# Sandwich block on eight cores: five narrower passes over the feed-forward weights instead of four, the normalisation chain in three steps, and half of the weighted scores added on VectorE

### Which function is being tuned?

```python
def attn(x, Wqkv, bqkv, Wout, bout):          # C=32 heads, K=64, per token
    xc = x.reshape(N, Ls, 32, 64)
    qkv = einsum('nlck,cki->nlci', xc, Wqkv) + bqkv
    q, k, v = split(qkv, 3, axis=-1)
    scores = einsum('nlcd,nled->nldce', q, k) / 64 ** 0.5   # 32 x 32 for each of 64 channels
    a = softmax(scores, axis=-1)
    ctx = einsum('nldcm,nlcd->nldm', a, v).transpose(0, 1, 3, 2)
    return (einsum('nlck,ko->nlco', ctx, Wout) + bout).reshape(N, Ls, 2048)

def ffn(x, w_gate, w_up, w_down):              # 2048 -> 8192 -> 2048
    return (silu(x @ w_gate.T) * (x @ w_up.T)) @ w_down.T

x = x + layernorm(attn(layernorm(x), ...))
x = x + layernorm(ffn(layernorm(x), ...))      # layernorm without scale and shift
```

### Which lines change?

Windows are no longer 512 tokens wide: five windows of 3, 3, 3, 4 and 3 chunks (384 or 512 columns) replace four of 4, so the weights are streamed five times (960 tiles instead of 768). The first piece stands in step 51 instead of 70; from there 1.8 pieces are put into each of 160 steps (three windows of 384), then 2 in each step. `NZ` goes from 66 to 51. The chain behind a chunk stands in steps 1 to 3 of the next chunk instead of 2 to 6, with each shift directly behind that step's scores, and the input normalisation of the next chunk moves from steps 0 and 1 to 5 and 6. From step 51, in steps 8 to 15 of each chunk, VectorE adds the two halves of the weighted scores (128x2048 each), and TensorE contracts the sum: four matmuls instead of eight. Of the 96 copies of weight tiles to bfloat16, 78 are issued ahead of the first weight tile and 18 between the tiles after. Every operation of the feed-forward part gets the width of its window; its other lines change alike and are left out here.

```diff
-NW = TOK // W
+WCH = (3, 3, 3, 4, 3)
+NW = len(WCH)
+C0 = [sum(WCH[:w]) for w in range(NW)]
...
-FFN0 = 70
-NSTEP = FFN0 + 64 * NW
+FFN0 = 51
 NE = 4
-NZ = 66
+NZ = 51
 NX = 4
 NR = 4
 NCAST = 8
+NCOPY = 96
+AHEAD = 78
+
+
+def pairs_added(n):
+
+    return sum(m >= FFN0 and m % 16 >= 8 for m in range(n))
+
+
+def first_piece(g):
+
+    s = max(g - FFN0, 0)
+    return min(9 * s // 5 if s < 160 else 288 + 2 * (s - 160), 96 * NW)
+
+
+NSTEP = FFN0 + 160 + (96 * NW - 288) // 2
+STEP_OF = [g for g in range(NSTEP) for _ in range(first_piece(g), first_piece(g + 1))]
+WSTEP = [STEP_OF[96 * w] for w in range(NW)] + [NSTEP]
...
-    s = g - FFN0
-    if s < 0 or s >= 64 * NW:
-        return []
-    w, r = divmod(s, 64)
-    return [(w, a) for a in range(3 * r // 2, 3 * (r + 1) // 2)]
+    return [divmod(x, 96) for x in range(first_piece(g), first_piece(g + 1))]
+
+
+def window_step(g):
+
+    w = max(v for v in range(NW) if WSTEP[v] <= g or v == 0)
+    return w, g - WSTEP[w]
...
+def direct(c):
+
+    return c < WCH[0] or c in (12, 15)
...
-            tensor.wait_ge(v_p, n + 1)
+            added = pairs_added(n + 1) > pairs_added(n)
+            if added:
+                tensor.wait_ge(v_pair, pairs_added(n + 1))
+            else:
+                tensor.wait_ge(v_p, n + 1)
+            js = 1 if added else 2
...
-            for j in range(2):
+            for j in range(js):
...
-                            start=(jj == 0 and j == 0), stop=(jj == 7 and j == 1),
+                            start=(jj == 0 and j == 0), stop=(jj == 7 and j == js - 1),
...
-                    mm = tensor.matmul(out=fps[fb + i].ap(),
+                    mm = tensor.matmul(out=fps[fb + i].ap()[:, 0:width(w)],
                                        lhsT=ring_sb[t % NR].ap()[:, ft * 128:(ft + 1) * 128],
-                                       rhs=xn2v[:, :, ft, :],
+                                       rhs=xn2v[:, 0:WCH[w], ft, :],
...
-                if k == 0:
+                if k == 5:
                     in_stats(c + 1)
                 elif 7 <= k < 15:
                     qkv(c + 1, k - 7)
             if 1 <= c <= NC:
-                if k == 2:
+                if k == 1:
                     out_stats(c - 1)
-                elif k == 4:
+                elif k == 2:
...
+            if pairs_added(n + 1) > pairs_added(n):
+                p0, p1 = es(n)[:, 0:2048], es(n)[:, 2048:4096]
+                vector.wait_ge(v_p, n + 1)
+                vector.tensor_add(out=p0, in0=p0, in1=p1).then_inc(v_pair, 1)
...
-            if k == 1 and c + 1 < NC:
+            if k == 2 and 1 <= c <= NC:
+                norm_math(3, c - 1)
+            elif k == 3 and 1 <= c <= NC:
+                norm_math(2, c - 1)
+            elif k == 6 and c + 1 < NC:
                 norm_math(1, c + 1)
-            elif k == 3 and 1 <= c <= NC:
-                norm_math(3, c - 1)
-            elif k == 4 and 1 <= c <= NC:
-                residual(c - 1)
-            elif k == 5 and 1 <= c <= NC:
-                norm_math(2, c - 1)
-            elif k == 6 and 1 <= c <= NC:
-                normed_res(c - 1)
             if g + 1 < NOP:
                 scores(g + 1)
+            if k == 2 and 1 <= c <= NC:
+                norm_shift(3, c - 1)
+                residual(c - 1)
+            elif k == 3 and 1 <= c <= NC:
+                norm_shift(2, c - 1)
+                normed_res(c - 1)
+            elif k == 6 and c + 1 < NC:
+                norm_shift(1, c + 1)
+                normed_in(c + 1)
...
-        x_after = {4: 2, 12: 3, 44: 4, 76: 5}
-        for n in range(96):
+        x_after = {4: 2, 12: 3, 44: 4, 72: 5}
+        for n in range(AHEAD):
...
         for t in range(NR, 192 * NW, 2):
-            if (t + 318) % 48 == 0 and 7 <= (t + 318) // 48 < NC:
-                load_x((t + 318) // 48)
+            if c < NC and STEP_OF[t // 2] >= 16 * (c - 3) + 9:
+                load_x(c)
+                c += 1
             tile(t)
+            n = AHEAD + t // 2 - 2
+            if n < NCOPY:
+                cast(n)
```

More of the change, by code:

```diff
@@ L28, with window_of, width, spilled @@
 NCAST = 8
-def atoms(g):
-    s = g - FFN0
-    if s < 0 or s >= 64 * NW:
-        return []
-    w, r = divmod(s, 64)
-    return [(w, a) for a in range(3 * r // 2, 3 * (r + 1) // 2)]
+NCOPY = 96
[8 more added lines that the diff above has]
+WSTEP = [STEP_OF[96 * w] for w in range(NW)] + [NSTEP]
+def atoms(g):
+    return [divmod(x, 96) for x in range(first_piece(g), first_piece(g + 1))]
+def window_step(g):
+    w = max(v for v in range(NW) if WSTEP[v] <= g or v == 0)
+    return w, g - WSTEP[w]
+def window_of(c):
+    return max(w for w in range(NW) if C0[w] <= c)
+def direct(c):
+    return c < WCH[0] or c in (12, 15)
+def width(w):
+    return 128 * WCH[w]
+def spilled(c):
+    return 16 * (c // NX + 1)
 def piece(a):
@@ L131, in build_program @@
     d_spill = [S_(f"d_spill{i}") for i in range(NX)]
-    d_stage = [S_(f"d_stage{i}") for i in range(3)]
+    d_stage = {c: S_(f"d_stage{c}") for c in range(NC) if not direct(c)}
     d_xn2 = [S_(f"d_xn2{i}") for i in range(3)]
@@ L284, in gate_up @@
                     if h == 0:
-                        if w > 0:
-                            for cl in range(3):
+                        for cl in range(WCH[w]):
+                            if direct(C0[w] + cl):
+                                tensor.wait_ge(v_xn2, 2 * (C0[w] + cl + 1))
+                            else:
                                 tensor.wait_ge(d_xn2[cl], 16 * w)
-                        tensor.wait_ge(v_xn2, 2 * (4 * w + 4))
                     if n >= 2:
@@ L417, in normed_res @@
             if direct(c):
-                xn = xn2v[:, c % 4]
-                if c >= 4:
-                    vector.wait_ge(p_tile, 192 * (c // 4 - 1) + 160)
+                w = window_of(c)
+                xn = xn2v[:, c - C0[w]]
+                if w > 0:
+                    vector.wait_ge(p_tile, 192 * (w - 1) + 160)
             else:
@@ L493, in gated @@
                 vector.wait_ge(p_tile, 192 * w)
-            vector.tensor_mul(out=gated_sb.ap()[:, hs * W:(hs + 1) * W],
-                              in0=m_sb[pb].ap(), in1=fps[fb + 1].ap()).then_inc(v_gated, 1)
+            vector.tensor_mul(out=gated_sb.ap()[:, hs * W:hs * W + wn],
+                              in0=m, in1=fps[fb + 1].ap()[:, 0:wn]).then_inc(v_gated, 1)
         def add_half(w, dt):
-            y = y2_sb.ap()[:, dt * W:(dt + 1) * W]
+            y = y2_sb.ap()[:, dt * W:dt * W + width(w)]
             vector.wait_ge(p_tile, 192 * w + 160 + 2 * dt + 2)
@@ L501, in add_half @@
                 vector.wait_ge(a_y2, 16 * w + 16)
-            vector.tensor_add(out=y, in0=y, in1=fps[dt % 2].ap()).then_inc(v_y2, 1)
+            vector.tensor_add(out=y, in0=y, in1=fps[dt % 2].ap()[:, 0:width(w)]).then_inc(v_y2, 1)
         def out_math(w):
-            n0 = 4 * w
+            n0, wn = 4 * w, width(w)
+            mean, var = mean4_sb.ap()[:, 0:wn], e1_sb.ap()[:, 0:wn]
             vector.wait_ge(p_st4, 16 * w + 16)
-            vector.tensor_scalar_mul(out=mean4_sb.ap(), in0=fps[2].ap(),
+            vector.tensor_scalar_mul(out=mean, in0=fps[2].ap()[:, 0:wn],
@@ L515, in out_math @@
                                         op1=ALU.subtract).then_inc(v_ln4, 1)
         def out_shift(w):
+            wn = width(w)
             vector.wait_ge(a_rs4, 2 * w + 2)
-            vector.tensor_mul(out=b4_sb.ap(), in0=mean4_sb.ap(),
-                              in1=a4_sb.ap()).then_inc(v_ln4, 1)
+            vector.tensor_mul(out=b4_sb.ap()[:, 0:wn], in0=mean4_sb.ap()[:, 0:wn],
+                              in1=a4_sb.ap()[:, 0:wn]).then_inc(v_ln4, 1)
         def final(w, dt):
-            n = 16 * w + dt
@@ L524, in final @@
-            y = y2_sb.ap()[:, dt * W:(dt + 1) * W]
+            n, wn = 16 * w + dt, width(w)
+            y = y2_sb.ap()[:, dt * W:dt * W + wn]
             if dt == 0:
                 vector.wait_ge(v_ln4, 4 * w + 4)
-            vector.tensor_mul(out=y, in0=y, in1=a4_sb.ap()).then_inc(v_fin, 1)
+            vector.tensor_mul(out=y, in0=y, in1=a4_sb.ap()[:, 0:wn]).then_inc(v_fin, 1)
             vector.wait_ge(v_fin, 3 * n + 1)
-            vector.tensor_sub(out=y, in0=y, in1=b4_sb.ap()).then_inc(v_fin, 1)
+            vector.tensor_sub(out=y, in0=y, in1=b4_sb.ap()[:, 0:wn]).then_inc(v_fin, 1)
@@ L533, in final @@
                 vector.wait_ge(d_out, 16 * n)
-            vector.tensor_add(out=outs_sb.ap(), in0=x2s_sb[dt % 2].ap(),
+            vector.tensor_add(out=outs_sb.ap()[:, 0:wn], in0=x2s_sb[dt % 2].ap()[:, 0:wn],
                               in1=y).then_inc(v_fin, 1)
         def last_tile(dt):
-            y = y2_sb.ap()[:, dt * W:(dt + 1) * W]
+            wn = width(NW - 1)
+            y = y2_sb.ap()[:, dt * W:dt * W + wn]
             if dt == 0:
                 vector.wait_ge(v_ln4, 4 * NW)
-                for i in range(4):
+                for i in range(WCH[-1]):
```

(111 more changed lines are left out.)

52 lines of the change are left out of this document (27 added, 25 removed).

### What did one profiled run look like?

One profiled execution on the slowest core, in us unless ns is written; L12 is line 12 of the kernel. 1 busy time (PEld: TensorE's weight loads), 2 busy tenths in 40 slices (PEclk: granted clock), 3 DMA queues, 4 the chain that ended last, 5 costly groups with the idle time before them and its releaser, 6 DMA issues.

```text
span 3631.2 us, 53240 instructions; the slowest of 8 cores (3621.1 to 3631.2 us)
## 1 busy us (share of the span) xinstructions
PE 3282.2 (90%) x18080; PEld 1557.3 (43%) x18080; DVE 2475.0 (68%) x2875; ACT 2014.5 (55%) x2905; POOL 260.4 (7%) x503
## 2 busy tenths in 40 slices
PE   3555558999999999999999999999999999999996
PEld 2333333444444444444444444444444444444442
DVE  4998898886888688886788788986888223101113
ACT  5887786675676556665666556565765122112210
POOL 1110100000000000000000000000000000000000
PEclk8666668999999999999999999999999999999998
DMA  9999954565655656675656657655556579766664
GB/s 125 116 117 114 117 75 108 131 144 136 145 135 140 157 126 158 149 158 134 148 131 142 149 132 169 149 144 140 139 134 162 135 156 188 162 155 151 151 151 139
DMA packets 157129, 509.47 MB, mean 140 GB/s; under 512 B 41792, under 2 KB 41792, under 8 KB 155200
## 3 DMA queue, kind: packets, MB, share of 16 engines
q0 software_dynamic: 60960, 261.68, 48.9%
q1 hardware_dynamic: 60048, 212.40, 15.5%
q10 hardware_dynamic: 35856, 31.99, 2.7%
HBM read 737.77 MB, written 80.22 MB: 225 GB/s over the span
## 4 chain that ended last, share of the span: by engine, by line
PE 76%; DVE 9%; issue 7%; ACT 6%; DMA 1%; DVEq 0%; ACTq 0%; POOLq 0%
PE fps L302 43%; PE fps L323 25%; PE acc L248 5%; DVE es_sb L439 2%; ACT es_sb L692 2%; DVE zs_sb L449 2%; ACT k_sb L675 1%; PE mps L183 1%; PE mps L229 1%; PE mps L178 1%; DVE es_sb L478 1%; DVE zs_sb L455 1%; ACT q_sb L675 1%; DMA ring_sb<-wgH 1%; ACT v_sb L675 1%
## 5 line engine op out<-in xcount | busy, mean ns | idle before, releaser
L302 PE MATMUL fps<-xn_sb,ring_sb 128*128 128x512 bf16 x8192 | 1809.9, 381 | 10.5 <-DVE e_sb L513 5.6
L302 PEld LDWEIGHTS fps<-xn_sb,ring_sb 128*128 128x128 bf16 x8192 | 791.2, 98 | 1007.2 <-issue 85.9
L692 ACT ACTIVATE es_sb<-es_sb 128x4096 bf16<-128x4096 bf16 x256 | 927.2, 3622 | 333.0 <-DVE es_sb L439 325.5
L323 PE MATMUL fps<-gated_sb,ring_sb 128*128 128x512 bf16 x4096 | 900.8, 379 | 0.0
L323 PEld LDWEIGHTS fps<-gated_sb,ring_sb 128*128 128x128 bf16 x4096 | 395.6, 98 | 490.4 <-issue 23.1
L478 DVE TENSOR_TENSOR es_sb<-es_sb,u_sb 128x4096 bf16<-128x4096 bf16 x256 | 586.8, 2292 | 28.0 <-DVE u_sb L474 1.9
L439 DVE TENSOR_TENSOR es_sb<-q_sb,k_sb 128x4096 bf16<-128x4096 bf16 x256 | 584.7, 2284 | 30.5 <-ACT q_sb L675 19.2
L486 DVE TENSOR_TENSOR m_sb<-m_sb,fps 128x512 bf16<-128x512 bf16 x256 | 175.7, 686 | 490.2 <-ACT m_sb L723 489.2
L715 ACT ACTIVATE e_sb<-fps 128x512 f32<-128x512 f32 x256 | 152.3, 595 | 434.1 <-PE fps L302 410.0
L248 PE MATMUL acc<-es_sb,wout_sb 128*64 128x512 bf16 x2048 | 311.0, 431 | 85.3 <-DVE es_sb L478 66.7
L449 DVE TENSOR_TENSOR zs_sb<-es_sb 128x2048 bf16<-128x2048 bf16 x256 | 312.1, 1219 | 17.0 <-ACT es_sb L692 17.0
(11 more groups left out here) (65 smaller groups left out, 1443.2 us busy)
## 6 DMA issues: line engine op xcount, KB each, us to landing
ring_sb<-wc SPq DMA_DIRECT2D x384, 512.0 KB, 4.9
ring_sb<-wgH POOLq DMA_DIRECT2D x256, 512.0 KB, 6.2
ring_sb<-wdH POOLq DMA_DIRECT2D x128, 512.0 KB, 6.2
wc<-wuH POOLq DMA_DIRECT2D x64, 512.0 KB, 38.8
wc<-wdH POOLq DMA_DIRECT2D x32, 512.0 KB, 39.0
yT<-outs_sb ACTq DMA_DIRECT2D x48, 256.0 KB, 6.0
xb_sb<-xH POOLq DMA_DIRECT2D x16, 512.0 KB, 11.5
x2h<-xb_sb ACTq DMA_DIRECT2D x16, 512.0 KB, 6.7
```

What stands on the lines that cost most here:

```text
L302: mm = tensor.matmul(out=fps[fb + i].ap(), lhsT=ring_sb[t % NR].ap()[:, ft * 128:(ft + 1) * 128], rhs=xn2v[:, :, ft, :], start=(ft == 0), ...
L323: mm = tensor.matmul(out=fps[dt % 2].ap(), lhsT=ring_sb[t % NR].ap()[:, sh * 128:(sh + 1) * 128], rhs=gated_sb.ap()[:, ht * W:(ht + 1) * W ...
L692: scalar.activation(out=es(n), in_=es(n), func=AF.Exp, scale=0.125).then_inc(a_exp, 1)
```

### What were the times without the change?

| | before |
|---|---|
| time, median of 3 runs (lowest to highest) | 3631.64 us (3629.72 to 3883.55) |
| profiled execution: its own time, span of the slowest core | 3632.8 us, 3631.2 us |
| spans of the eight cores | 3621.1 to 3631.2 us |
| busy: TensorE, VectorE, ScalarE | 3282.2 us (90%), 2475.0 us (68%), 2014.5 us (55%) |
| DMA, mean over the span | 509.47 MB, 140 GB/s |
| chain that ended last | PE 76%, DVE 9%, issue 7%, ACT 6%, DMA 1% |

### What was expected?

From the first feed-forward piece TensorE was taken as the bound: -130 and -53 us gave about 3450 us by TensorE alone; +60, +25 and +10 given back made 3545 us, range 3475 to 3645.

### Faster or slower?

Run time went up by 2.4%.

The changed kernel takes 3717.35 us (median of 4 runs, 3715.8 to 3723.4) against 3632.3 us: the ratio is 1.024, 95% interval 1.022 to 1.026. It is slower by 85 us.

The account below looks back on a forecast made before the run.

Parts of the forecast that it names:

- +95 for its waiting: Time given back across the kernel: +60 us beside attention, +25 us for late copies, +10 us for narrow passes running alone.
- A start in step 51 is worth 130 us: First feed-forward piece in step 51, near 409 us: 19 steps of waiting move out of TensorE's way, -130 us.
- Half of the contraction is -53 us: TensorE contracts only half in 102 steps, 0.54 us saved in each, -53 us.
- VectorE and TensorE run level beside attention: Attention steps with pieces: VectorE about 11.3 us a step against some 11.0 for TensorE; 0.4 us on 160 steps, +60.
- The late copies cost 25 us, the rest is hidden: Eighteen copies among the first weight tiles, 4.4 us each at 120 GB/s, partly hidden: +25 us.
- Five narrow passes cost TensorE what four cost: All feed-forward pieces: column count unchanged, a piece falls from 6.95 to an estimated 5.2 us at 384 columns; no added time.
- The rival, tiles that no longer land in time: Ring of four tiles fails to cover landing; 384 narrow pieces take 5.8 us, not 5.2: +230, 3775 us; slower given 0.09.
- the forecast had put 10: Narrow pass without attention: DMA share rises from 0.64 to 0.85, near saturation when results leave too, +10 us.

### Why was the prediction wrong?

The forecast was 3545 us, faster; the kernel takes 3717 us, slower than the 3632 us before. Two parts of the change cause the loss, and the larger are the late copies, the 18 of the 96 copies of weight tiles that stand between the first weight tiles. With them left out the kernel took 3653 us (64 us less), with the added halves undone 3684 us (33 us less), and with both 3628 us, level with the kernel before (ratio 0.9992, 0.998 to 1.0004).

By the trace the account from the kernel before is: first feed-forward piece 133 us earlier (559.6 to 426.6 us), TensorE busy 57 us longer from there (2999.8 to 3056.5), TensorE idle 165 us longer (37.0 to 201.6), 5 us less behind the last matmul: +83 us in the two profiled spans. The forecast's sum in the same terms was -130 for the start, -53 for TensorE's work and +95 for its waiting. So two steps failed: TensorE's work grew by 57 us where the sum had it fall by 53, and its waiting grew by 165 us instead of 95.

- **A start in step 51 is worth 130 us.** The start came 133 us earlier, in part by luck: the 19 steps had taken 147.9 us in the kernel before, not 130, and the first piece now waited 20.7 us for its tile. The step that failed is the one from the start to the end: only TensorE's waiting can be taken out of the 19 steps, not its work for attention, which now stands beside the pieces. With the added halves undone the contractions behind the first piece took 223.2 us instead of the 201.4 us of the kernel before, projections and statistics 132 instead of 116: 38 us that the sum left out. Even without the late copies and the halves, where the first piece came 141 us earlier, TensorE was busy 65 us longer from there and idle 72 us longer, so next to nothing was left.
- **Half of the contraction is -53 us.** It took 42 us off TensorE. (The sum counted 102 steps; there are 104, and by its own price of 0.54 us they would be 56 us.) But 42 us on TensorE were bought with 127 us on VectorE, and undoing it made the kernel 33 us faster. In the kernel before, where the pieces are wider and VectorE had more room, the same addition gained 5 us only: 22 of 41 us returned as waits of the contraction.
- **VectorE and TensorE run level beside attention: 0.4 us on each of 160 steps, +60.** Right in kind, too small in size. Steps 70 to 211 took 12.05 us each (1698.5 us for 141) instead of the forecast 11.4; TensorE was idle for 0.86 us of each. With the late copies left out and the halves undone a step still took 11.83 us, 0.54 us of it idle, so the halves explain only a part. VectorE's mean was not the surprise: it was busy 10.4 us a step, and the forecast had 10.7. The forecast averaged VectorE over steps; its load is not even. In the timeline of VectorE in the changed kernel, one step with an added half, two gated pieces and one tile of the result (start, length), and the contraction of TensorE that waited for it:

```profile
1191.46 2.28 DVE L484 TENSOR_TENSOR es_sb<-q_sb,k_sb 128x4096 bf16<-128x4096 bf16 x1
1193.67 0.55 DVE L536 TENSOR_TENSOR m_sb<-m_sb,fps 128x384 bf16<-128x384 bf16 x1
1194.32 0.55 DVE L543 TENSOR_TENSOR gated_sb<-m_sb,fps 128x384 bf16<-128x384 bf16 x1
1194.79 1.22 DVE L494 TENSOR_TENSOR zs_sb<-es_sb 128x2048 bf16<-128x2048 bf16 x1
1196.11 1.62 DVE L500 TENSOR_TENSOR zs_sb<-zs_sb 128x1024 bf16<-128x1024 bf16 x3
...
1198.41 2.29 DVE L523 TENSOR_TENSOR es_sb<-es_sb,u_sb 128x4096 bf16<-128x4096 bf16 x1
1200.81 1.23 DVE L529 TENSOR_TENSOR es_sb<-es_sb 128x2048 bf16<-128x2048 bf16 x1
...
1204.61 2.29 DVE L484 TENSOR_TENSOR es_sb<-q_sb,k_sb 128x4096 bf16<-128x4096 bf16 x1
```

```profile
1202.18 1.06 PE L290 MATMUL acc<-es_sb,wout_sb 128*64 128x512 bf16 x4 [7.16 <-DVE es_sb L529]
```

  From one score to the next are 13.15 us without a gap of more than 0.24 us, while TensorE stood idle for 7.16 us until the addition at 1200.81 had ended. With the contraction moved behind the first piece of the step the contraction's waits nearly vanished, the pieces then waited 48.7 us for VectorE's gating, and the kernel took 3746 us: VectorE's work in such steps, not the place where TensorE asks for it, is what it waits for.
- **The late copies cost 25 us, the rest is hidden.** This term was mis-sized: they cost 64 us, near the whole 79 us of their bandwidth (18 times 4.4 us). Little could hide them, since the DMA engines were busy 93% of steps 51 to 70. With all copies ahead of the first tile the first piece started at 509 us and the kernel took 3740 to 3760 us. So it is the copies, not the attention steps, that limit how early the pieces can run.
- **Five narrow passes cost TensorE what four cost.** Not quite; the sum put nothing for it. At its full rate a narrow matmul costs what its columns say (a run of 32 takes 5.36 us against 7.08). But the 12,288 narrow matmuls took 2104 us, 75 us more than three quarters of the rate of the wide ones in the same kernel (676 us for 3,072). The changed kernel's pieces from 427 to 3690 us:

```profile
L346 PE MATMUL fps<-xn_sb,ring_sb 128*128 128x384 bf16 x8192 | 1410.1, 332 | 106.3 <-DMA ring_sb<-wc 50.4 <-DMA ring_sb<-wgH 45.3 <-DVE e_sb L562 7.6
L367 PE MATMUL fps<-gated_sb,ring_sb 128*128 128x384 bf16 x4096 | 694.1, 329 | 19.3 <-DMA ring_sb<-wdH 10.6 <-DVE gated_sb L543 4.4 <-DMA ring_sb<-wc 3.7
L346 PE MATMUL fps<-xn_sb,ring_sb 128*128 128x512 bf16 x2048 | 450.5, 379 | 2.3 <-DVE e_sb L562 2.2
L367 PE MATMUL fps<-gated_sb,ring_sb 128*128 128x512 bf16 x1024 | 225.8, 379 | 0.0
```

  One part is shown: behind a wait 16 narrow matmuls took 4.44 us and, without one, 2.77. How the rest divides was not tested.
- **The rival, tiles that no longer land in time at 5.8 us a piece instead of 5.2, +230 us.** It told the right side by the wrong way. In the last pass, with no attention beside it, a piece took 5.62 us (539.9 us for 96, results of the window before included), but TensorE waited only about 20 us for tiles there, where the forecast had put 10, and about 20 us in steps 70 to 211. Most of the late tiles stood beside the copies: from the first piece to step 70 the waits for tiles behind that piece were 49 us.

Two further losses are only accounted for by the trace, not isolated: the last pass's 20 us of waits for tiles (its DMA share is 0.88), and the waits that the kernel still has without copies and halves. The chain in three steps, the earlier end of TensorE's help with the row sums and the five passes were not undone singly; what each is worth stays open.

### What carries over to other kernels?

An earlier start gains only the waiting that it removes: move along the work of the skipped stretch, and ask whether what feeds the new start, here copies in the DMA queues, is done by then. Take the load of the engine that comes second by its heaviest steps, not by its mean, before you hand it work: 42 us saved on TensorE for 127 us on VectorE lost 33 us where VectorE's heavy steps had no gap left. When a wait goes away at one instruction, look for it at the next one before you call it gone.

### What did the runs show of the hardware?

The copies stand in GpSimd's queue, yet tiles in SyncE's queue landed in 15.1 us beside them and in 7.0 us without them. The Trainium skill, "DMA: Bandwidth & Descriptors", section "Rules for kernel authors", says that transfers issued from different engines run on the same 16 DMA engines and interleave; this trace agrees.

TensorE's granted clock was 0.97 in steps 70 to 211, with waits of up to 7 us, and 1.00 in steps 211 to 255, with hardly any. Here are two groups of 16 narrow matmuls in TensorE's timeline of the changed kernel, the first behind a wait:

```profile
543.87 4.44 PE L346 MATMUL fps<-xn_sb,ring_sb 128*128 128x384 bf16 x16 [4.56 <-DMA ring_sb<-wc]
...
548.58 2.77 PE L346 MATMUL fps<-xn_sb,ring_sb 128*128 128x384 bf16 x16
```

The first lost 1.67 us on top of its wait of 4.56. The granted clock was 0.62 over the first group (543.8 to 548.3 us), so most of it ran at the lower of the two levels, 1.2 of 2.4 GHz, and 1.00 over the second (548.5 to 551.4 us). The Trainium skill, "TensorE: Matmul & The Clock Gate", section "Part 1: The HAM clock gate", says that an idle TensorE falls to 1.2 GHz and returns to 2.4 GHz once it has been busy; this trace agrees.
